# A recommendation tower on one core: another order of packing, layers and transposes in the last two tiles

## What was changed

The pieces of tile 14 are issued by SyncE and ScalarE in turn (6 and 5), those of tile 15 by SyncE, ScalarE and GpSimd in turn (4, 4 and 3). Each of the engines waits for the copies of all four Gram parts first; ScalarE issues after its own copies. Tile 15 gets a body of its own: layer 1 of tile 13 behind the second group's transposes, layer 2 behind the third's, layer 3 behind the fourth's, then layer 1 of tile 14, then the transposes of the last group, two fields in each bank, emptied by ScalarE and VectorE. ScalarE does the ReLUs of tile 13 after the copy of the third group, and those of tile 14 before its half of the last group. Layer 2 of tile 14 follows the Gram products.

```diff
-    BY_POOL = 4
+
+    QUEUES = {TILES - 2: ("sp", "act"), TILES - 1: ("sp", "act", "pool")}
...
+        def share(t, queue):
+
+            queues = QUEUES.get(t, ("sp",)) if isinstance(t, int) else ("sp",)
+            return [piece for i, piece in enumerate(pieces) if queues[i % len(queues)] == queue]
+
+        def pack_share(eng, queue, u, t):
+
+            eng.wait_ge(gram_copied_dve, HALVES * (t + 1) + 2)
+            eng.wait_ge(gram_copied_act, HALVES * (t + 1) + 2)
+            for piece in share(t, queue):
+                if there(t + 1):
+                    pack_piece(eng, u, piece, packed[u])
+                elif queue == "pool":
+                    pack_piece(eng, u, piece, packed_by_pool[piece[4]])
+                else:
+                    pack_piece(eng, u, piece, last_packed[piece[4]])
...
-                for piece in pieces if there(t + 1) else pieces[:-BY_POOL]:
-                    pack_piece(sp, u, piece, packed[u] if there(t + 1) else last_packed[piece[4]])
+                pack_share(sp, "sp", u, t)
...
+        def empty_last(copy, eng, half):
+
+            b, turn = bank_and_turn(1, TILES // 2 - 1, TILES - 1, "cold", NC - 1 + half)
+            eng.wait_ge(tp_ready[b], turn + 1)
+            copy_features(copy, 1, b, COLD_GROUPS[NC - 1][half * 2:][:2]).then_inc(tp_copied[b], 1)
...
+            def last_tile(u, k, t):
+                for i in range(NC - 1):
+                    if i == 3:
+                        relu2(t - 2)
+                    empty_cold(copy, dve, 0, u, k, t, i)
+                empty_last(copy, dve, 1)
+                copy_grams(u, t, lambda h: None)
...
+                if isinstance(t, int) and "act" in QUEUES.get(t, ()):
+                    pack_share(act, "act", u, t)
+
+            def last_tile(u, k, t):
+                place_dense(u, t)
+                for i in range(NC - 1):
+                    if i == 3:
+                        relu1(t - 2)
+                    empty_cold(copy, act, 1, u, k, t, i)
+                relu1(t - 1)
+                empty_last(copy, act, 0)
+                copy_grams(u, t)
+                pack_share(act, "act", u, t)
...
+            def last_transposes(u, k, t):
+
+                pe.wait_ge(gathered[u][NC - 1], 16 * len(COLD_GROUPS[NC - 1]) * (k + 1))
+                for half in range(2):
+                    b, turn = bank_and_turn(u, k, t, "cold", NC - 1 + half)
+                    bank_free(b, turn)
+                    for m, f in enumerate(COLD_GROUPS[NC - 1][half * 2:][:2]):
+                        last = pe.transpose(tp[b][:, m * P:(m + 1) * P],
+                                            rows[u][:, row_at[f] * D:(row_at[f] + 1) * D], ident[:, :])
+                    last.then_inc(tp_ready[b], 1)
...
+            def last_tile(u, k, t):
+
+                layer1_wait(u, k - 1)
+                transposes(u, k, t, 0)
+                transposes(u, k, t, 1)
+                layer1(u, t - 2)
+                transposes(u, k, t, 2)
+                layer2(t - 2)
+                transposes(u, k, t, 3)
+                layer3(t - 2)
+                layer1_wait(1 - u, k)
+                layer1(1 - u, t - 1)
+                last_transposes(u, k, t)
+                gram_wait(u, k, t)
+                for h in range(HALVES):
+                    gram_half(u, t, h)
+                layer2(t - 1)
...
-            layer1_wait(0, TILES // 2 - 1)
-            layer1(0, TILES - 2)
-            layer3(TILES - 3)
-
+            over_tiles(pe, tile, tile0, weights_here, last_tile)
 
             pe.wait_ge(gram_copied_dve, HALVES * TILES + 2)
             pe.wait_ge(gram_copied_act, HALVES * TILES + 2)
@@ -776,17 +832,16 @@
                 pe.matmul(last_h1p(c), w1d[:, c * P:(c + 1) * P], dense[:, (TILES - 1) * P:], start=True, stop=False)
             for q, n in enumerate(zrows):
                 if q == 1:
-                    layer2(TILES - 2)
-                if q == ZC - 1:
-                    pe.wait_ge(packed_by_pool, 16 * BY_POOL)
-
-                pe.wait_ge(last_packed[q], 16 * sum(piece[4] == q for piece in pieces[:-BY_POOL]))
+                    layer3(TILES - 2)
+
+                pe.wait_ge(last_packed[q], 16 * sum(piece[4] == q for queue in ("sp", "act")
+                                                    for piece in share(TILES - 1, queue)))
+                pe.wait_ge(packed_by_pool[q], 16 * sum(piece[4] == q for piece in share(TILES - 1, "pool")))
                 for c in range(C1):
                     last = pe.matmul(last_h1p(c), w1z[0:n, q * N1 + c * P:q * N1 + (c + 1) * P],
                                      z[1][0:n, q * P:(q + 1) * P], start=False, stop=q == ZC - 1)
                     if q == ZC - 1:
                         last.then_inc(last_h1_ready, 1)
-            layer3(TILES - 2)
```

More of the change, by code:

```diff
@@ L74, in bank_and_turn @@
         if kind == "cold":
-            special = {0: (0, 1, 3, 5, 6)[i], 1: EACH + NH + i, TILES - 1: NH + EACH * (TILES - 1) + i}
+            special = {0: (0, 1, 3, 5, 6)[i % NC], 1: EACH + NH + i, TILES - 1: NH + EACH * (TILES - 1) + i}
             c = EACH * u + NH + NH + i
@@ L105, in build @@
     LAYER1_AFTER = (0, 1, 2, 3)
-    LAYER1_AFTER_LAST = (0, 1, 2, 2)
-    BY_POOL = 4
+    QUEUES = {TILES - 2: ("sp", "act"), TILES - 1: ("sp", "act", "pool")}
     HALF = 8
@@ L190, in build @@
         last_packed = [sem(f"last_packed{c}") for c in range(ZC)]
-        packed_by_pool = sem("packed_by_pool")
+        packed_by_pool = [sem(f"packed_by_pool{c}") for c in range(ZC)]
         h1_ready = sem("h1_ready")
@@ L224, in build, with over_tiles @@
         block = ctx.enter_context(nc.Block())
-        def over_tiles(eng, tile, first=None, between=None):
+        def over_tiles(eng, tile, first=None, between=None, last=None):
             (first or tile)(0, 0, 0)
@@ L235, in over_tiles @@
             tile(0, TILES // 2 - 1, TILES - 2)
-            tile(1, TILES // 2 - 1, TILES - 1)
+            (last or tile)(1, TILES // 2 - 1, TILES - 1)
         def there(t):
@@ L293, in pack @@
             def pack(u, k, t):
-                sp.wait_ge(gram_copied_dve, HALVES * (t + 1) + 2)
-                sp.wait_ge(gram_copied_act, HALVES * (t + 1) + 2)
-                for piece in pieces if there(t + 1) else pieces[:-BY_POOL]:
-                    pack_piece(sp, u, piece, packed[u] if there(t + 1) else last_packed[piece[4]])
+                pack_share(sp, "sp", u, t)
             over_tiles(sp, pack)
@@ L323, in _ @@
             over_tiles(pool, gather)
[L325 to L328, removed]
+            pack_share(pool, "pool", 1, TILES - 1)
         def copy_gram(copy, u, h, js):
@@ L466, in tile @@
                 first = isinstance(t, int) and t == 1
-                if not first and there(t + 1):
+                if not first:
                     for g in range(NH):
@@ L483, in after @@
                 def after(h):
-                    if h == 0 and there(t - 2) and there(t + 1):
+                    if h == 0 and there(t - 2):
                         relu2(t - 2)
@@ L490, in tile @@
                 copy_grams(u, t, after)
-                if not there(t + 1):
-                    relu2(t - 2)
-            over_tiles(dve, tile, tile0)
+            def last_tile(u, k, t):
[5 more added lines that the diff above has]
+                copy_grams(u, t, lambda h: None)
+            over_tiles(dve, tile, tile0, last=last_tile)
             relu2(TILES - 2)
@@ L584, in tile @@
                     next_ids(u, t)
-                    if there(t + 1):
-                        for g in range(NH):
-                            empty_hot(copy, act, 1, *of_tile(t, u, k), g)
+                    for g in range(NH):
+                        empty_hot(copy, act, 1, *of_tile(t, u, k), g)
                 place_dense(u, t)
@@ L593, in tile @@
                 for i in range(NC):
-                    if i == NC - 2 and not there(t + 1):
-                        relu1(t - 2)
                     empty_cold(copy, act, 1, u, k, t, i)
-                if there(t - 2) and there(t + 1):
+                if there(t - 2):
                     relu1(t - 2)
@@ L602, in tile @@
                 copy_grams(u, t)
+                if isinstance(t, int) and "act" in QUEUES.get(t, ()):
[10 more added lines that the diff above has]
+                pack_share(act, "act", u, t)
             def weights_here():
                 act.wait_ge(weights_loaded, 16 * len(weight_loads))
-            over_tiles(act, tile, tile0, weights_here)
-            relu1(TILES - 2)
+            over_tiles(act, tile, tile0, weights_here, last_tile)
             for c in range(0, C1, 2):
@@ L653, in gram_wait @@
                 for i in (NC - 2, NC - 1):
-                    b, turn = bank_and_turn(u, k, t, "cold", i)
+                    b, turn = bank_and_turn(u, k, t, "cold", i + (not there(t + 1)))
                     pe.wait_ge(tp_copied[b], turn + 1)
@@ L740, in tile @@
                 for i in range(NC):
```

(11 more changed lines are left out.)

## What the kernel has to compute

```python
e = jnp.stack([tbl_0[ids[:, 0]], ..., tbl_25[ids[:, 25]]], axis=1)        # 2048 x 26 x 128
sd = jnp.einsum('bfd,bd->bf', e, dense)
ss = jnp.einsum('bfd,bgd->bfg', e, e)
pairs = ss[:, iu, ju]                                                     # upper triangle
h = jnp.concatenate([dense, sd, pairs, dense], axis=1)
h = jnp.maximum(h @ W_top1 + b_top1, 0.0)                                 # 512
h = jnp.maximum(h @ W_top2 + b_top2, 0.0)                                 # 256
y = h @ W_top3
```

## Where the time went without the edit

| what | value |
|---|---|
| time, median of three | 439.16 us |
| profiled execution | 439.46 us, span 437.6 us |
| busy: PE, POOL, DVE, ACT | 87%, 71%, 52%, 41% |
| granted TensorE clock, mean | 0.984 |
| ScalarE done copying the Gram products of tile 14; of tile 15 | 399.45 us; 423.82 us |
| SyncE issues the pieces of tile 14 | first at 399.52, last at 407.6 us |
| layer 1 of tile 13 ends; ScalarE's four ReLUs of it | 403.34; 403.38 to 404.52 us |
| Gram products of tile 14, two of its four parts, at full clock | 3.58 us |
| layer 1 of tile 14 on TensorE, then layer 3 of tile 13 | 422.52 to 426.11, to 426.23 us |

### Its profile

The page is one execution under the profiler, slowest core; times in us unless marked ns, Lnnn a source line. Parts: engine busy times, 40 slices in busy tenths (PEclk is TensorE's granted clock), DMA queues, the critical chain, the costliest instruction groups (busy, mean ns, idle before and its releaser), DMA issues.

```text
span 437.6 us, 11157 instructions
## 1 busy us (share of the span) xinstructions
PE 378.8 (87%) x4450; PEld 372.6 (85%) x4450; DVE 229.6 (52%) x572; ACT 178.5 (41%) x322; POOL 311.1 (71%) x331
## 2 busy tenths in 40 slices
PE   0076889989989898989899898989899898988597
PEld 0065888989989898989899898989899898988596
DVE  5566534765463727465564727374655636344052
ACT  3453341444353444344452534354443434346051
POOL 5877777777777777777777777777777777777210
PEclk9998899999999999999999999999999999999889
DMA  7994221323323232323223142323223231222100
GB/s 191 284 275 102 76 72 51 93 67 81 80 53 108 53 101 56 101 59 91 66 54 106 49 107 53 98 59 98 62 73 84 54 106 49 71 57 66 31 10 10
DMA packets 29510, 36.74 MB, mean 84 GB/s; under 512 B 8983, under 2 KB 21589, under 8 KB 29364
## 3 DMA queue, kind: packets, MB, share of 16 engines
q0 software_dynamic: 10368, 21.03, 18.4%
q1 hardware_dynamic: 17108, 9.95, 9.2%
q10 hardware_dynamic: 2016, 5.51, 4.0%
HBM read 33.37 MB, written 0.01 MB: 76 GB/s over the span
## 4 chain that ended last, share of the span: by engine, by line
PE 40%; POOL 38%; issue 16%; DMA 2%; DVE 2%; ACT 0%; POOLq 0%; DVEq 0%
POOL rows L314 38%; PE tp L634 16%; PE gp L664 12%; PE h1p L676 4%; PE tp L645 3%; DMA rows<-in_tbl,idx 2%; PE h2p L686 2%; PE h1p L674 1%; DVE feats L344 1%; PE gp L785 1%; DVE onehot L383 0%; ACT feats L515 0%; DVE w1z L390 0%; PE gp L776 0%; PE h1p L686 0%
## 5 line engine op out<-in xcount | busy, mean ns | idle before, releaser
L314 POOL DMA_INDIRECT rows<-in_tbl,idx x320 | 308.0, 963 | 99.3 <-issue 96.0
L664 PE MATMUL gp<-feats 128*123 128x104 f32 x1024 | 122.9, 278 | 21.2 <-ACT feats L515 8.6
L634 PE MATMUL tp<-onehot,table_part 125*128 125x128 bf16 x2304 | 135.0, 222 | 7.0 <-issue 6.1
L634 PEld LDWEIGHTS tp<-onehot,table_part 125*128 125x128 bf16 x2304 | 133.6, 100 | 7.8 <-issue 7.8
L664 PEld LDWEIGHTS gp<-feats 128*123 128x123 f32 x1024 | 118.0, 194 | 24.3 <-issue 24.3
L515 ACT ACTIVATE dots<-gp 27x208 f32<-27x208 f32 x128 | 79.3, 620 | 86.9 <-PE gp L664 86.2
L515 ACT ACTIVATE feats<-tp 128x256 f32<-128x256 f32 (+2 forms) x87 | 56.5, 722 | 141.8 <-PE tp L634 75.1
L344 DVE COPY feats<-tp 128x256 f32<-128x256 f32 (+2 forms) x89 | 54.8, 671 | 113.2 <-PE tp L634 69.5
L335 DVE COPY dots<-gp 27x208 f32<-27x208 f32 x128 | 77.3, 604 | 62.1 <-PE gp L664 61.2
L645 PE MATMUL tp<-ident,rows 128*128 128x128 f32 x320 | 49.3, 277 | 26.4 <-DMA rows<-in_tbl,idx 24.3
L383 DVE TENSOR_SCALAR onehot<-hot_ids,row_of 125x384 bf16<-125x384 f16 x256 | 66.0, 321 | 4.7 <-ACT hot_ids L515 4.7
(11 more groups left out here) (35 smaller groups left out, 65.1 us busy)
## 6 DMA issues: line engine op xcount, KB each, us to landing
hot_ids<-in_hot_ids ACTq DMA_DIRECT2D x14, 384.0 KB
rows<-in_tbl,idx POOLq DMA_INDIRECT x320
dots<-in_tbl SPq DMA_DIRECT2D x6, 448.0 KB
dense<-in_dense_by_tile SPq DMA_DIRECT2D x1, 1024.0 KB, 12.7
hot_ids<-in_hot_ids SPq DMA_DIRECT2D x2, 384.0 KB
z<-dots SPq DMA_DIRECT2D x16, 39.0 KB
w<-in_W_top SPq DMA_DIRECT2D x1, 512.0 KB
z<-dots SPq DMA_DIRECT2D x16, 30.0 KB
```

The source lines that it names most:

```text
L314: pool.indirect_dma_start(rows[u][:, row_at[f] * D:(row_at[f] + 1) * D], None, io[f"tbl_{f - 1}"][:, :], bass.IndirectOffsetOnAxis(idx[u][ ...
L634: last = pe.matmul(tp[b][:, s * P:(s + 1) * P], part[:, rows_at:rows_at + D], onehot[g][:, hots:hots + P], start=c == 0 and i == 0, stop=c ...
L664: last = pe.matmul(gp[h % 2][0:P - PAD + NF, c * P:c * P + PER * (NF - 1)], feats[u][:, b * PAD:(b + PER - 1) * PAD + NF], batch[:, b:b + ...
```

## Timing with the edit

New time over old: 1.0080, so slower.

The changed kernel takes 443.81 us (median of 15 runs, 441.72 to 445.25) against 440.16 us for the kernel before in the same comparison (15 runs, 437.16 to 442.65): ratio 1.0080, 95% interval 1.0056 to 1.0104. The predicted range ended at 441.0.

A forecast was written before the change was run, and what follows sets the result against it. GpSimd's gathers were taken to bound the kernel up to 400 us, then a TensorE chain: 2.7 to 3.3 us saved, Gram products ending 0.9 to 2 later, a possible clock fall eating 2; 0.5 saved expected, 438.7 us (436.2 to 441.0).

The forecast's parts named there:

- ScalarE's issues: Ahead of ScalarE's first copy of tile 15: five pieces of tile 14 from 399.5, 3.0 to 4.0 us; ReLUs end near 407 to 408.
- The cost ahead of the Gram products: Before tile 15's Gram products: their start moves from 412.43 to 416.2 to 417.3; they end 0.9 to 2 us later.
- strongest way to a slower end: Clock falls at 407, layer 1 of tile 14 ends at 418, SyncE's and ScalarE's issues slow one another: 441.5 us.
- the allowance: Layers 2 and 1, tile 15: new waits at 402 to 408 may lower the clock, eating 2 us or so.
- The Gram products at the full clock: Tile 15's Gram products on TensorE: 7.2 us at the full clock instead of 10.09 us at 0.50.
- The saving behind the Gram products: Gram products' end to tile 15's layer 1 end: fewer issues per queue, 6.2 to 6.8 us instead of 9.5, 2.7 to 3.3 saved.
- the sum: Whole kernel: saving behind the Gram products against cost ahead, 0.7 to 2.4 us saved before a possible clock fall.

## Afterwards

### Why the prediction was wrong

It forecast 438.7 us (436.2 to 441.0), a small gain; the kernel became 0.8% slower (443.81 against 440.16 us, ratio 1.0056 to 1.0104).

**The main cause is ScalarE's share of the packing of tile 14.** With that share alone added to the kernel before, it took 442.90 us, ratio 1.0094 (1.0058 to 1.0130); with the whole change except that share, 439.25 us, ratio 1.0004 (0.9966 to 1.0041). In the changed kernel five issues kept ScalarE from 400.7 to 405.3 us, ahead of its copy of tile 15's first group; the third transposes need the bank that this copy frees, the ReLUs of tile 13 stand behind the next copy, and layers 2 and 1 behind those.

**ScalarE's issues: under-sized, but close.** The prediction put them at 3.0 to 4.0 us and the end of the ReLUs at 407 to 408. They took 4.5 us, since one of the five took 1.36, and the ReLUs ended at 410.0, of which 1.2 us is a later start of the whole stretch. The long one was no accident of this execution: wherever ScalarE issued pieces of tile 14, the second of the five took 1.35 or 1.36 us, in three traces; why is not shown.

**The cost ahead of the Gram products: the step that failed, and in it the half clock most of all.** The prediction let ScalarE's share move the start of tile 15's Gram products from 412.4 us to between 416.2 and 417.3, and some 2 us further if the clock fell. They started at 423.2, or 422.0 without the later start of the whole stretch. Over the runs, taking that share out of the change lowered the median by 4.6 us.

In the trace the largest part of this is the half clock. The prediction counted layers 2 and 1 at the full clock, allowed "2 us or so" for a fall, and kept a fall at 407 with 441.5 us as its strongest way to a slower end. The fall came a microsecond sooner: TensorE had nothing to do from 403.8 to 406.9, the granted clock went from 1.00 to 0.51 in the stretch from 406 to 408, and it read 0.50 up to 418 and 0.58 up to 420. At 1.2 GHz layer 2 took 3.8 us and the second chunk of layer 1 1.7 us, where 2.05 and 0.9 are their times at 2.4 GHz. With TensorE kept busy in the two waits by matmuls that nobody reads, the clock stayed at 1.00 and the Gram products started 18.3 us after the Gram copies of tile 14 instead of 22.5: 4.2 us in the trace, twice the allowance. In the median that kernel gained only 1.2 us on the changed one (442.58), so how the 4.6 us divide between the half clock and the later start itself stays open. In the kernel before, too, the clock fell to half after a wait of TensorE, of 3.4 us. The Trainium skill, "TensorE: Matmul & The Clock Gate", Part 1, says that "the default state is throttled, and activity releases the throttle". The trace with the filled waits agrees: 1.00 throughout, where the same order without them fell to 0.50.

**The Gram products at the full clock: right.** They took 7.1 us instead of 10.1, against 7.2 forecast.

**The saving behind the Gram products: right in direction, its cause wrong, its size a little high.** The prediction took seven issues on SyncE for what made that stretch 9.5 us, and counted on 6.2 to 6.8 us; it took 7.3, with 2.6 us for three issues and 2.1 for the landing where 1.8 to 2.4 and 1.9 were put. In the kernel before, TensorE's own work filled the 9.5 us, with 3.6 us of layer 1 of tile 14 in it and 0.08 of waiting:

```profile
422.52 0.24 PE h1p L674 x2
...
426.23 1.00 PE gp L776 x8
427.23 0.89 PE gp L785 x8
428.12 1.79 PE h2p L686 x16
429.91 0.89 PE gp L785 x8
430.80 0.08 issue
```

Packing tile 15 over three queues alone, with layer 1 left in its place, gained nothing (441.01 against 440.05 us, ratio 0.9983 to 1.0063), and the stretch even grew to 10.5, as ScalarE's issues there stood ahead of the ReLUs of tile 14. So faster packing alone could not give the 2.2 us: layer 1 of tile 14 had to be out of the way, and it then lay ahead of the Gram products.

**What the sum left out: the slack of the rows.** The prediction took the gathered rows for what sets the pace and counted from their landing. In the kernel before that is so at the end: from 230 us on its chain of waits runs through the gathers alone, and the last transposes waited 3.4 us for rows:

```profile
PE tp L645 <- DMA rows<-in_tbl,idx: 3.4, 1, 3.4
```

A TensorE that came late from the earlier tiles cost nothing there until that was used up. In the changed kernel the chain runs from the Gram copies of tile 14 to the end without that wait, and from 230 us to those copies it runs mostly on TensorE. These copies ended between 399.5 and 404.9 us in the profiled executions of the kernel before, the changed one and four variants, in code that is the same in all. With ScalarE's share of tile 14 alone added to the kernel before they ended at 404.9; its last gather was issued at 409.6, and the last transposes came only at 418.9, so the slack was used up. It fits that the change with SyncE alone packing tile 14 took 36.1 us from those copies to the end of the span, 2.1 less than before, and yet was not shown to be faster (ratio 1.0004). This is read from the traces and was not tried by itself.

### What to carry to other kernels

An issue of a transfer is work of the engine that makes it: 0.8 us each here, and everything behind it in that engine's program moves. Before an issue is handed to an engine, ask what it would have done next and who waits for that; a low busy share (ScalarE's 41%) does not answer it. And if TensorE is made to wait, price the work behind the wait at both clock levels, and keep the dearer sum as a case of its own.

### What was not expected of the hardware

- Issues did not get cheaper on a second queue. With SyncE and ScalarE issuing at once one took 0.81 and 0.79 us at the median, against 0.77 to 0.79 for SyncE in the kernel before; what the second queue bought is that the eleven pieces of tile 14 were issued within 4.9 us rather than 8.8. The Trainium skill, "DMA: Bandwidth & Descriptors", section "Issuing engines are not separate DMA queues", says that issuing from several engines "will only save the time on the sequencer it takes to initiate the DMA, which is usually small relative to the DMA itself". Here that time was saved, as it says; it was not small, 0.8 us of issue beside 1.8 to 2.1 us to landing.
- Once at half, the clock stayed there longer where TensorE kept having waits: from 406 to beyond 418 us in the changed kernel, with waits of 2.0 us ahead of layer 2 and 0.6 ahead of layer 3, and from 412 to beyond 418 in the kernel before, where the Gram products ran without one. Two traces do not show what held it.
